# Feed-forward block of a two-layer decoder: ScalarE quantises the input, the down-projection steps move ahead of the last product, and the output projection is loaded in quarters beside the convolution

### Which function is being tuned?

```python
def activation_quant(x):                      # per row
    s = 127 / clip(max(abs(x), axis=-1), 1e-5)
    return clip(round(x * s), -128, 127) / s
def weight_quant(w):                          # ternary
    s = 1.0 / clip(mean(abs(w)), 1e-5)
    return clip(round(w * s), -1, 1) / s
def bit_linear(x, w):
    return activation_quant(x) @ weight_quant(w).T
def ffn(x, w_gate, w_up, w_down, ln_weight):  # 256 -> 1024 -> 256
    h = silu(bit_linear(x, w_gate)) * bit_linear(x, w_up)
    h = ln_weight * h * rsqrt(mean(h * h) + 1e-6)
    return bit_linear(h, w_down)
x = x + ffn(layernorm(x), ...)
# layer 1, much later:
out = einsum('bsi,oi->bso', catq, wproj) * (proj_in_scale * proj_w_scale)
```

### What was edited?

ScalarE forms the rounded input of batches 2 to 7 (`quantise_x`), with two activations of 128 x 256; VectorE keeps batches 0 and 1. VectorE instead of ScalarE applies the layer norm of batches 2 to 7. The down steps of the first five batches (`FIRST = 5`), and the scaling of batches 0 and 1, are placed on VectorE ahead of the product of the last batch; their rounding and turning are issued on ScalarE ahead of the last sum of squares. `wproj` is loaded in four transfers of 1024 KB, three of them each after one of the raw ternary weights has been consumed, the fourth after the convolution has read the context; three of its squares stand in ScalarE's list ahead of pieces 8 to 11, and the fourth ahead of the second square root of the feed-forward stage. The four squares in the feed-forward loops are gone.

```diff
--- before.py
+++ after.py
@@ -638,6 +638,11 @@
             src = a[name]
             sp.dma_start(raw[n].rearrange("p (c n) -> p c n", n=src.shape[1]),
                          src.rearrange("(c p) n -> p c n", p=P)).then_inc(raw_loaded, 16)
+        for n in range(3):
+            sp.wait_ge(k.ternary_ready, n + 1)
+            w.load_proj(sp, n)
+        sp.wait_ge(kv_ready, NHC)
+        w.load_proj(sp, 3)
 
     def lift_taps(pool):
         pool.memset(ones, 1.0).then_inc(ones_ready, 1)
@@ -704,7 +709,7 @@
         for n in range(3):
             link(act.activation(raw[n], raw[n], ACT.Copy, scale=w_inv[:, n:n + 1], bias=ROUND))
             act.activation(flat[n], raw[n], ACT.Sign, bias=k.eps[:, 3:4]).then_inc(k.ternary_ready, 1)
-        for i in range(2, 12):
+        for i in w.SQUARES[2:15]:
             w.square(act, i, junk)
 
     def tensor(pe):
@@ -743,25 +748,24 @@
     A = Arena(k.arena)
     h = [A.take([FF]) for _ in range(B)]
     lnw = A.take([FF])
-    xi = A.take([D])
+    xi = [A.take([D]) for _ in range(2)]
     sg = A.take([FF])
     raw = [k.XT[:, c, :] for c in range(KC)]
     xq = [A.take([D], BF16) for _ in range(2)]
     xqT = [A.take([KC, P], BF16) for _ in range(2)]
     hq = [A.take([FF], BF16) for _ in range(2)]
     hqT = [A.take([FC, P], BF16) for _ in range(2)]
-    small = A.take([14, B])
+    small = A.take([13, B])
     k.junk = A.take([2048], BF16)
     assert A.at <= 15360, A.at
-    amax, ainv, aq, gstep, ustep, ss, hmax, hms, hr, hstep, hq_scale, dstep, minus_half, offset = (
-        small[:, i, :] for i in range(14))
+    amax, ainv, aq, gstep, ustep, ss, hmax, hms, hr, hstep, hq_scale, dstep, minus_half = (
+        small[:, i, :] for i in range(13))
     gate, up, down = k.ternary
     GATE, UP = (4, 0), (6, 2)
-    FIRST = 6
+    FIRST = 5
 
     lnw_loaded = k.sem("ff_lnw_loaded")
     steps_ready = k.sem("ff_steps_ready")
-    offset_ready = k.sem("ff_offset_ready")
     xq_ready = k.sem("ff_xq_ready")
     xqT_psum = k.sem("ff_xqT_psum")
     xqT_ready = k.sem("ff_xqT_ready")
@@ -783,10 +787,7 @@
         return ps[:, bank:bank + 2, :].rearrange("p a n -> p (a n)")
 
     def sync(sp):
-        sp.wait_ge(k.x_done, 2)
-        sp.wait_ge(k.ternary_ready, 3)
         sp.dma_start(lnw, a["ln_ffn0"].broadcast_to([P, FF])).then_inc(lnw_loaded, 16)
-        k.proj.load_proj(sp)
 
     def vector(dve, link):
         def steps(first, n):
@@ -796,16 +797,15 @@
             link(dve.tensor_reduce(amax[:, some], k.XN[:, some, :], AX.X, ALU.max, apply_absolute_value=True))
             link(dve.tensor_scalar(amax[:, some], amax[:, some], 1e-5, None, ALU.max))
             dve.tensor_scalar(gstep[:, some], amax[:, some], k.wmean[:, 0:1], 1.0 / 127.0, ALU.mult, ALU.mult)
-            dve.tensor_scalar(ustep[:, some], amax[:, some], k.wmean[:, 1:2], 1.0 / 127.0, ALU.mult,
-                              ALU.mult).then_inc(steps_ready, 1)
+            dve.tensor_scalar(ustep[:, some], amax[:, some], k.wmean[:, 1:2], 1.0 / 127.0, ALU.mult, ALU.mult)
             link(dve.reciprocal(ainv[:, some], amax[:, some]))
-            link(dve.tensor_scalar(aq[:, some], ainv[:, some], 127.0, None, ALU.mult))
+            dve.tensor_scalar(aq[:, some], ainv[:, some], 127.0, None, ALU.mult).then_inc(steps_ready, 1)
 
         def front(b):
+            dve.wait_ge(steps_ready, 1)
             wait(dve, xq_ready, b)
-            link(dve.tensor_scalar(xi, k.XN[:, b, :], aq[:, b:b + 1], ROUND, ALU.mult, ALU.add))
-            wait(dve, xqT_psum, b - 1)
-            dve.tensor_scalar(xq[b % 2], xi, -ROUND, None, ALU.add).then_inc(xq_ready, 1)
+            link(dve.tensor_scalar(xi[0], k.XN[:, b, :], aq[:, b:b + 1], ROUND, ALU.mult, ALU.add))
+            dve.tensor_scalar(xq[b % 2], xi[0], -ROUND, None, ALU.add).then_inc(xq_ready, 1)
 
         def multiply(b):
             dve.wait_ge(up_psum, b + 1)
@@ -832,39 +832,30 @@
         def scale(b):
             dve.tensor_scalar(h[b], h[b], hq_scale[:, b:b + 1], ROUND, ALU.mult, ALU.add).then_inc(hq_scaled, 1)
 
-        def quantise(b):
-            scale(b)
-            dve.wait_ge(hq_scaled, b + 1)
-            dve.tensor_scalar(hq[b], h[b], -ROUND, None, ALU.add).then_inc(hq_ready, 1)
-
         k.norm_apply(dve, link, 4, k.X, range(0, 2))
         k.norm_stats(dve, link, k.X, range(2, B))
         steps(0, 2)
         front(0)
         front(1)
-        dve.wait_ge(k.std_ready, 6)
-        link(dve.reciprocal(k.rstd[:, 2:B], k.std[:, 2:B]))
-        dve.scalar_tensor_tensor(offset[:, 2:B], k.mv[:, 2:B, 0], -1.0, k.rstd[:, 2:B], ALU.mult,
-                                 ALU.mult).then_inc(offset_ready, 1)
+        k.norm_apply(dve, link, 5, k.X, range(2, B))
+        steps(2, B - 2)
         for b in range(B):
-            if b and b + 2 < B:
-                front(b + 2)
+            if b == B - 1:
+                link(last)
+                down_steps(0, 0, FIRST)
+                scale(0)
+                scale(1)
             multiply(b)
             if b:
                 last = biggest(b - 1)
-            if b == 0:
-                steps(2, B - 2)
-                front(2)
         link(last)
-        down_steps(0, 0, FIRST)
-        quantise(0)
-        quantise(1)
+        scale(2)
         link(biggest(B - 1))
-        scale(2)
+        scale(3)
         down_steps(1, FIRST, B)
         for b in range(B):
-            if b + 3 < B:
-                scale(b + 3)
+            if b + 4 < B:
+                scale(b + 4)
             if b:
                 k.early_stats(dve, link, b - 1, added)
             dve.wait_ge(down_psum, b + 1)
@@ -880,15 +871,23 @@
             act.copy(xqT[b % 2].rearrange("p c t -> p (c t)"),
                      ps[:, GATE[b % 2], 0:P].bitcast(BF16)).then_inc(xqT_ready, 1)
 
+        def quantise_x(b):
+            act.wait_ge(steps_ready, 2)
+            wait(act, xq_ready, b)
+            link(act.activation(xi[1], k.XN[:, b, :], ACT.Copy, scale=aq[:, b:b + 1], bias=ROUND))
+            act.wait_ge(xqT_psum, b - 1)
+            act.activation(xq[b % 2], xi[1], ACT.Copy, bias=-ROUND).then_inc(xq_ready, 1)
+
         def silu(b):
             act.wait_ge(gate_psum, b + 1)
-            if b in (0, 2):
-                act.wait_ge(steps_ready, 1 + b // 2)
+            act.wait_ge(steps_ready, 2 if b > 1 else 1)
             wait(act, h_raw, b)
             act.activation(sg, pair(GATE[b % 2]), ACT.Silu, scale=gstep[:, b:b + 1]).then_inc(silu_ready, 1)
 
         def square(b):
             act.wait_ge(h_raw, b + 1)
+            if b == 0:
+                act.wait_ge(k.proj.squared, 16)
             wait(act, sq_done, b)
             act.activation(k.junk[:, 0:FF], raw[b % 2], ACT.Square, accum_out=ss[:, b:b + 1]).then_inc(sq_done, 1)
 
@@ -900,35 +899,32 @@
 
         def rounded(b):
             act.wait_ge(hq_scaled, b + 1)
-            act.wait_ge(hqT_psum, b - 1)
+            wait(act, hqT_psum, b - 1)
             act.activation(hq[b % 2], h[b], ACT.Copy, bias=-ROUND).then_inc(hq_ready, 1)
 
         k.norm_scalar(act, 4, range(0, 2))
+        act.wait_ge(k.proj.squared, 15)
+        k.proj.square(act, 15, k.junk)
         k.norm_scalar(act, 5, range(2, B))
         act.activation(k.warm[:, :], k.eps[:, 0:1], ACT.Silu)
         front(0)
-        act.wait_ge(offset_ready, 1)
-        for b in range(2, B):
-            act.activation(k.XN[:, b, :], k.X[:, b, :], ACT.Identity, scale=k.rstd[:, b:b + 1],
-                           bias=offset[:, b:b + 1]).then_inc(k.xn_ready, 1)
         for b in range(B):
             silu(b)
             if b + 1 < B:
                 front(b + 1)
+            if b + 2 < B:
+                quantise_x(b + 2)
             if b:
                 square(b - 1)
-            if b in (4, 6):
-                act.wait_ge(sq_done, b)
-                k.proj.square(act, 10 + b // 2, k.junk)
-                act.wait_ge(k.proj.squared, 11 + b // 2)
+        rounded(0)
+        rounded(1)
+        turned(0)
         square(B - 1)
-        act.wait_ge(sq_done, B)
         for b in range(B):
-            turned(b)
+            if b:
+                turned(b)
             if b + 2 < B:
                 rounded(b + 2)
-            if b < 2:
-                k.proj.square(act, 14 + b, k.junk)
 
     def tensor(pe):
         pe.wait_ge(k.ternary_ready, 3)
@@ -973,7 +969,7 @@
                 turn(b + 1)
             pe.wait_ge(hqT_ready, b + 1)
             if b < 2:
-                pe.wait_ge(h_raw, B)
+                pe.wait_ge(h_raw, B - 1)
             wait(pe, added, b - 1)
             for c in range(FC):
                 last = pe.matmul(ps[:, 6 + b % 2, 0:D], hqT[b % 2][:, c, :], down[:, c, :], start=(c == 0),
@@ -1267,6 +1263,7 @@
     ORDER = ("q", "qx", "k", "v")
     COLS = {"q": NQ * HD, "qx": NQ * HD, "k": G * HD, "v": G * HD}
     SPLIT = 1024
+    SQUARES = (*range(8), 12, 13, 14, *range(8, 12), 15)
     RANGE = 60000.0
 
     def __init__(self, k):
@@ -1330,9 +1327,11 @@
```

(14 more changed lines are left out.)

### What does the profiler show before the change?

The page is one execution under the profiler, slowest core; times in us unless marked ns, Lnnn a source line. Parts: engine busy times, 40 slices in busy tenths (PEclk is TensorE's granted clock), DMA queues, the critical chain, the costliest instruction groups (busy, mean ns, idle before and its releaser), DMA issues.

```text
span 1119.6 us, 15487 instructions
## 1 busy us (share of the span) xinstructions
PE 961.7 (86%) x5250; PEld 599.7 (54%) x5250; DVE 780.9 (70%) x1301; ACT 641.0 (57%) x1509; POOL 505.1 (45%) x392
## 2 busy tenths in 40 slices
PE   5989796546577765689999999999989999999998
PEld 3656543233122223566667777777766565555554
DVE  4578789778999987788887776788875353332223
ACT  2555485677899735777777767777662332111110
POOL 4222364341687823587777666776653322000000
PEclk9899798868798997899999999999999999999999
DMA  9734001400000000000000522000030000000000
GB/s 337 288 130 151 1 0 42 136 0 1 0 1 0 1 0 1 1 1 1 1 2 1 138 59 65 1 1 1 1 130 4 1 1 1 1 20 0 1 1 19
DMA packets 24222, 43.12 MB, mean 39 GB/s; under 512 B 3600, under 2 KB 19920, under 8 KB 22608
## 3 DMA queue, kind: packets, MB, share of 16 engines
q1 hardware_dynamic: 24144, 42.14, 11.1%
HBM read 41.08 MB, written 1.05 MB: 38 GB/s over the span
## 4 chain that ended last, share of the span: by engine, by line
PE 60%; DVE 21%; issue 8%; ACT 8%; POOL 3%; DMA 0%; DVEq 0%; ACTq 0%; SPq 0%; POOLq 0%
PE ps L2337 13%; PE ps L2358 9%; PE ps L1909 4%; PE ps L1922 4%; DVE arena L1116 4%; PE ps L1868 4%; PE ps L1876 3%; ACT ps L2182 3%; PE ps L1893 3%; DVE ps L1112 3%; PE ps L1901 2%; PE ps L1883 2%; PE ps L445 2%; PE ps L2347 2%; DVE arena L1121 2%
## 5 line engine op out<-in xcount | busy, mean ns | idle before, releaser
L2376 DVE TENSOR_TENSOR arena<-arena,ps 128x512 f32<-128x512 f32 (+1 forms) x56 | 38.5, 687 | 146.1 <-ACT arena L2369 143.9
L2369 ACT ACTIVATE arena<-ps,arena 128x512 f32<-128x512 f32 (+1 forms) x56 | 38.4, 686 | 156.0 <-PE ps L2337 156.0
L2261 POOL TENSOR_TENSOR arena<-arena 128x4 f32<-128x4 f32 x96 | 98.8, 1029 | 49.7 <-DVE arena L2033 47.1
L2358 PE MATMUL ps<-wide,arena 128*128 128x256 f32 (+1 forms) x448 | 106.3, 380 | 0.0
L2182 ACT ACTIVATE ps<-ps,arena 128x128 f32<-128x128 f32 x256 | 88.4, 355 | 28.3 <-DVE arena L2012 28.3
L2174 ACT ACTIVATE arena<-ps,ones 128x512 f32<-128x512 f32 x96 | 68.1, 786 | 61.2 <-PE ps L1883 61.2
L2358 PEld LDWEIGHTS ps<-wide,arena 128*128 128x128 f32 (+1 forms) x448 | 84.7, 190 | 17.9 <-issue 1.8
L2337 PE MATMUL ps<-XT,wide 128*128 128x512 f16 (+1 forms) x384 | 93.3, 379 | 0.0
L2012 DVE TENSOR_REDUCE arena<-ps 128x4 f32<-128x512 f32 x64 | 43.7, 689 | 53.2 <-PE ps L1893 53.1
L1876 PE MATMUL ps<-wide,arena 128*128 128x512 f16 x256 | 67.0, 398 | 13.6 <-ACT arena L2174 7.1
L1116 DVE TENSOR_TENSOR_SCAN arena<-arena,ps 128x1024 f32<-128x1024 f32 x32 | 73.2, 2286 | 1.6 <-POOL arena L1255 0.6
(11 more groups left out here) (345 smaller groups left out, 2323.3 us busy)
## 6 DMA issues: line engine op xcount, KB each, us to landing
side<-in_wproj SPq DMA_DIRECT2D x1, 4096.0 KB, 16.8
wide<-in_w_down SPq DMA_DIRECT2D x1, 3584.0 KB, 13.7
side<-in_w_gate SPq DMA_DIRECT2D x1, 3520.0 KB, 18.5
side<-in_w_up SPq DMA_DIRECT2D x1, 3520.0 KB, 12.7
wide<-in_w_gate SPq DMA_DIRECT2D x2, 1728.0 KB, 12.0
side<-in_w_up SPq DMA_DIRECT2D x3, 1024.0 KB, 9.3
arena<-in_taps SPq DMA_DIRECT2D x1, 2048.0 KB, 10.9
wide<-in_wq SPq DMA_DIRECT2D x1, 2048.0 KB, 18.4
```

The lines of the kernel that those rows point to most:

```text
L2261: pool.tensor_tensor(rs[:, j, :], var[:, j, :], minus_half[:, j, :], ALU.pow).then_inc(rs_ready, 1)
L2358: last = pe.matmul(self.out(b), self.hid[n % 2][0:m, b * S:(b + 1) * S], self.down[0:m, j, :], start=(j == 0 and b % 2 == 0), stop=(j == M ...
```

### How long did it take before?

| what | value |
|---|---|
| median time of three runs | 1121.2 us (1116.79 to 1121.25) |
| the profiled execution's own time | 1121.44 us |
| its span in the profile | 1119.6 us |
| mean granted TensorE clock | 0.945 |
| busy: TensorE, VectorE, ScalarE, GpSimd | 961.7, 780.9, 641.0, 505.1 us |
| granted clock of 197.0 to 209.2 us, of 209.2 to 225.6 us | 0.64, 0.96 |
| granted clock of 241 to 249 us, of 249 to 262 us | 0.50, 0.77 |
| the load of `wproj`, issue to landing | 16.8 us |
| one square of a quarter of `wproj` on ScalarE (L1357), mean | 1903 ns, and 187 ns to read the sum |
| SiLU (L888), sum of squares (L893), turned input (L880), mean | 1111, 1063 and 364 ns |
| turned hidden rows (L898), rounding (L904), mean | 1007 and 1060 ns |
| GpSimd product with the norm weight (L995), mean | 2353 ns |

### Faster or slower?

Faster: a run takes 1.2% less time than it did.

The changed kernel took 1106.46 us, the median of four runs (1105.48 to 1106.63), against 1121.11 us before on the same chips: ratio 0.9877, 95% interval 0.9852 to 0.9901. It is 1.2% faster. The profiled execution took 1106.63 us, its span is 1104.8 us, the mean granted clock 0.953.

What follows compares the result with a forecast made beforehand. It took VectorE as pacing the first loop, then ScalarE at 3.5 us a batch. Gains of about 4, 2 to 3 and 3 to 5 us were summed to 9 to 12, taken as 10: 1111.5 us, between 1105 and 1117.5.

Steps and rivals of the forecast that it cites:

- Rounding on VectorE sets the pace of the first loop: Feed-forward first loop: VectorE takes 4.11 us from product to product, 1.54 of it rounding; without it ScalarE bounds at 3.5 us.
- The start of the loop gains about 4 us: Start of the first loop: batch 2 no longer rounded behind the first product and four small steps; gain about 4 us.
- Six rounds at 3.5 to 3.8 us: First loop: six cycles at 3.5 to 3.8 us in place of 4.1; with its companion terms, gain 2 to 3 us.
- 1.5 us for the down steps placed ahead of the last product: End of the first loop: a cost of 1.5 us, subtracted from the gain of the six cycles.
- no square before the eighth SiLU: First loop: no square delays the eighth SiLU any more; counted within the 2 to 3 us gain.
- An earlier start of the down loop: Down loop: start no longer waits for six batches' root and steps and two VectorE roundings; whole term 3 to 5 us.
- two squares out of it and two roundings into it: Down loop: two squares, 4 us on ScalarE, leave and two roundings enter; part of the 3 to 5 us gain.
- the half clock: Down loop: at half clock TensorE needs 2.6 us a batch, so part of the gain is given back.
- TensorE's wait of 8.43 us: Between the up product and the first turned hidden block: TensorE stands 8.43 us, all for VectorE.
- The four squares fit into idle stretches of ScalarE outside the two loops: Three fit into ScalarE's 7.58 us GpSimd wait, one before the second square root; nothing lost if quarters land in about 5 us.
- The feared case: Each quarter lands in 16.8 us; third square and pieces 8 to 11 hold the layer norm some 17 us: 1128 us.
- Nearly all of it reaches the end: After the last row is added: the scan is paced by its own chain, so nearly all of 9 to 12 us remains.

### Why was the prediction right, and where its terms were off?

The kernel became 14.7 us faster (1121.11 to 1106.46 us, ratio 0.9877). The main cause is that two engines were relieved in the stretches that they set: VectorE of the input rounding, which the start and the rounds of the first loop waited for, and ScalarE of the four 2.1 us squares of the output projection, of which two stood in the first loop and two in the down loop (from the first to the last addition of a down-projected row block). In the profiled executions the feed-forward stage went from 69.85 to 54.43 us, and two kernels between them split those 15.4 us. With the early load and squares alone the stage took 64.87 us: 5.0 us. With everything but the input rounding of batches 2 to 7 moved it took 61.60 us: 3.3 us more, for the layer norm and its steps, the down steps and the rounding of the hidden rows of batches 0 and 1. The input rounding is the remaining 7.2 us. The shares depend on the order in which they are taken: the squares put back alone into the changed kernel cost 6.8 us, the down steps put back alone 1.5 us. In timed runs the squares alone gave 4.7 us, and the rounding put back alone cost 5 to 6 us, less than its 7.2 us in the one profile.

- **Rounding on VectorE sets the pace of the first loop.** Right. With the rounding put back alone, VectorE's products of SiLU and up projection were 4.1 us apart again instead of 3.15, and the kernel took 1111.94 us. What the prediction did not see is why an instruction that takes 0.35 us beside an idle GpSimd took 1.54 us in the loop: it ended when GpSimd's 2.35 us product ended. The maximum of 128x1024 took 1.21 us beside the same product and without it, and the rounding on ScalarE took 0.51 us with it and without it. The Trainium skill, "SBUF — State Buffer", section "Who interferes with whom", says that a VectorE instruction in a mode that uses both ports needs the pair that it shares with GpSimd, that whoever issues first holds it for the whole instruction while the other blocks, that a VectorE instruction with two inputs in SBUF contends with one of GpSimd that reads SBUF, that a reduction on this chip never contends, and that ScalarE waits for nobody. The four durations agree with it.

- **The start of the loop gains about 4 us.** Right: from the start of the stage to the second product it went from 18.49 to 13.77 us, 4.7 us. Of these 3.3 are the rounding of batch 2, whose second half took 2.37 us beside GpSimd's product where it stood behind the first product, and 1.4 the layer norm and steps set ahead of the loop.

- **Six rounds at 3.5 to 3.8 us, less 1.5 us for the down steps placed ahead of the last product, and no square before the eighth SiLU: 2 to 3 us.** The net was 1.1 us, and both terms were off. The round was 3.15 us, since an activation starts before the one ahead of it has ended (1.09 us of SiLU, 1.00 us to the next start). But the down steps and scalings cost 4.0 us, not 1.5: the last product came 6.62 us behind the one before, and 2.60 us when they alone were put behind it. Their first operation, a product of 128x5 numbers, took 2.04 us because GpSimd was at work. Timelines of GpSimd and VectorE in the changed kernel:

```profile
221.05 2.34 POOL L991 TENSOR_TENSOR arena<-XT,arena 128x1024 f32<-128x1024 f32 x1
```

```profile
221.37 2.04 DVE L825 TENSOR_TENSOR arena<-arena 128x5 f32<-128x5 f32 x1
223.44 0.17 DVE L826 TENSOR_SCALAR arena<-arena 128x5 f32<-128x5 f32 x1
```

- **An earlier start of the down loop, two squares out of it and two roundings into it, with part of the gain given back because TensorE needs 2.6 us a batch there at half clock: 3 to 5 us.** This is the step that missed. The two pieces gained 9.6 us: 3.05 us from the last product to the first addition, 6.55 us in the loop. The loop was nearly all ScalarE's work: ScalarE was busy 15.98 of 16.62 us before, 11.98 of 12.01 us with the squares alone removed, 10.04 of 10.07 us after. Before, TensorE did need 2.6 us a batch at half clock for two batches, but ScalarE waited for it only once, for 0.59 us. Taking the squares away alone shortened the loop by 4.6 us, and the granted clock rose from 0.66 to 0.93 by itself, with TensorE busy 10.68 of 12.01 us instead of 13.37 of 16.62. Raising the clock to 0.79 with filler matmuls and leaving the squares shortened the loop by 0.5 us and the kernel by nothing (ratio 1.001). In the changed kernel the loop took 10.07 us at 0.89 and at 1.00 alike. So the half clock, which the prediction kept as a bound, went for the most part when the squares went. The remaining 1.9 us are one round of ScalarE: with the squares alone removed it had 13 instructions left in the loop, after the whole change 11, as one rounding and one copy of 1.85 us together were done before the first addition. What the rounding of the hidden rows of batches 0 and 1 on ScalarE gave of the 3.05 us at the loop's start was not tested alone. The prediction also put TensorE's wait of 8.43 us before the first turned hidden block down to VectorE alone, while 2.08 us of it VectorE itself waited for the last SiLU, which stood behind a square on ScalarE.

- **The four squares fit into idle stretches of ScalarE outside the two loops.** Right: the wait for GpSimd that three of them fill went from 7.58 to 1.30 us, and the quarters of the weight landed in 5.5 us (median). The feared case, in which every quarter takes the 16.8 us of the whole and the kernel 1128 us, did not come about.

- **Nearly all of it reaches the end.** Nearly. From the last addition to the first recurrence of the scan the changed kernel takes 1.3 us more: its transpositions and first products ran 3.37 and 4.02 us instead of 2.70 and 3.43, at a clock of 0.78 against 0.83. With filler matmuls in the gap ahead of them this stretch was back at its old length in the profile; in timed runs such a gain could not be told from none (0.9874 against 0.9877). Behind the first recurrence the changed kernel took 0.7 us more still, and its stage began 1.3 us earlier, both within what the same program does from one execution to the next. The sum is -15.42 + 1.26 + 0.68 - 1.32 = -14.80 us, the difference of the spans (1119.6 and 1104.8 us).

The forecast of 10 us was a third short. The terms added up to 9 to 12 us, and the same pieces gained 15.4 us, so the sum missed; the 1106.46 us lay inside the stated range of 1105 to 1117.5 us only because that was much wider than the sum. That the first loop gained less than forecast also hid part of the error in the down loop.

### What carries over to other kernels?

Before a low granted clock is taken for the bound of a loop, look at which engine has no gap in it: here ScalarE was busy 96% of the loop, and when its two squares left, the clock rose on its own. Where an instruction takes several times what it takes elsewhere (1.54 against 0.35 us), look at what ends together with it: here it was GpSimd's product, and moving the rounding from VectorE to ScalarE saved that wait too. Work moved into an idle stretch pays if it stood on the engine that sets another stretch: four squares, three of them put into a 7.58 us wait and one into a 3.52 us wait, took 5 us from a stage that ran later.

### What did the runs show of the hardware that was not expected?

- A product of 128x5 numbers on VectorE took 2.04 us in the changed kernel and 2.23 us with the rounding put back, and both times it ended within 0.03 us of GpSimd's product of 128x1024. One of 128x2 beside an idle GpSimd took 0.15 us in the kernel before. The cost of the small operation was the other engine's remaining time.
- TensorE's clock was not held through a wait of 4.55 us by 4.05 us of filler matmuls ahead of it (the first transpositions took 1.03 us for eight), but after 2.75 us of filler and a wait of 2.47 us the same transpositions took 0.62 us.
